# Three fused layers on one core: an earlier first load, a split block of weight products, one transfer for the row maxima, and eight matmuls of zeros ahead of their turn

## What was changed

The first pack of constants is cut in two: a small one (layer-norm matrices and vectors) that ScalarE's queue loads at once, and a second (identity, query, key and value weights) on SyncE's queue behind the first image. ScalarE no longer waits for five fills of GpSimd before it loads its function table, and its twelve copies of the identity into `sel` come after the first layer norm's Exp instead of before its Square. GpSimd no longer fills all of `VT` with zeros. `products` is cut in two, with four maxima pieces between, and stands one piece later. Three transfers for the row maxima become one. Ahead of the turn of the first half's maxima, TensorE issues eight matmuls of zeros into bank `R[:, 0, :]`, which nobody reads before it is overwritten. The lists that interleave the later stages have new entries of the same length.

```diff
-FIRST = {"mean_c": P, "center": P, "vectors": len(VECTORS), "eye": C, "wq": P, "wk": P, "wv": P}
+FIRST = {"mean_c": P, "center": P, "vectors": len(VECTORS)}
+SECOND = {"eye": C, "wq": P, "wk": P, "wv": P}
...
 MAX_AT = (
     (
-        0, 0, 0, 0, 1, 1, 1, 6, 6, 7, 8, 8, 10, 10, 11, 12, 13, 15, 15, 15, 15, 16, 21, 21, 21, 21, 21, 22, 24, 29, 34),
+        0, 0, 1, 1, 2, 3, 4, 4, 6, 7, 7, 7, 7, 10, 10, 13, 13, 15, 16, 18, 18, 18, 18, 18, 18, 18, 18, 25, 29, 29, 33),
...
@@ order_of_stages
-        out += [*pieces[:RELAY_AT], ("relay", 0, h + 1) if h + 1 < H0 else ("products",), *pieces[RELAY_AT:]]
+        out += [*pieces[:RELAY_AT], *([("relay", 0, h + 1), *pieces[RELAY_AT:]] if h + 1 < H0 else [pieces[RELAY_AT], ("products", 0), *pieces[RELAY_AT + 1:], ("products", 1)])]
...
@@ sync
             load_x(0, 1, "x0_in")
-            sp.dma_start(pack["first"][:], a["first"]).then_inc(g["first_in"], 16)
+            sp.dma_start(pack["second"][:], a["second"]).then_inc(g["second_in"], 16)
             sp.dma_start(pack["early"], a["early"]).then_inc(g["early_in"], 16)
...
-                for p in range(PARTS):
-                    sp.dma_start(QX[b % 2][KQ + p:KQ + p + 1, half, :, :].rearrange("o h (t n) -> o (h t) n", n=P),
-                                 mx_part[p * ROWS:(p + 1) * ROWS, :]).then_inc(g["shift_in"], 16)
+                sp.dma_start(QX[b % 2][KQ:KQ + PARTS, half, :, :].rearrange("p h (t n) -> p (h t) n", n=P),
+                             mx_part[:, :]).then_inc(g["shift_in"], 16)
...
@@ gpsimd
             for i in range(2):
-                nc.gpsimd.memset(VT[i][:], 0.0).then_inc(g["pool_fills"], 1)
-            pool.wait_ge(g["pool_fills"], 3)
-            for i in range(2):
                 nc.gpsimd.memset(VT[i][:, :, :, HD:HP], 1.0).then_inc(g["pool_fills"], 1)
...
@@ tensor
             def ln_var(b, which, i):
                 if which == 1 and b < 1:
-                    keep_clock(5)
+                    keep_clock(2)
...
             def max_rows(b, half):
 
+                if (b, half) == (0, 0):
+                    keep_clock(8, xbd16[:, 0, :], R[:, 0, :])
                 pe.wait_ge(g["negmax"], 2 * b + half + 1)
...
-            def products():
-
+            def products(part):
+
+                if part:
+                    return products_u()
                 pe.wait_ge(g["early_in"], 16)
...
                 last.then_inc(g["abd_mm"], 1)
+            def products_u():
                 for h in range(H1):
                     for half in range(2):
                         last = mm(O[half_rows(half), h * C:(h + 1) * C],
...
@@ scalar
+            def rows_of_parts():
+                act.wait_ge(g["sel_zero"], 1)
+                act.wait_ge(g["second_in"], 16)
+                for q in range(2):
+                    for i, r in enumerate(PART_OF_ROW[q]):
+                        last = A(sel[:, q, r, i, :], t["eye"], ACT.Copy)
+                last.then_inc(g["sel_done"], 1)
...
                 A(buf["ln_r"], buf["ln_l"], ACT.Exp, scale=-0.5).then_inc(g["ln_rstd"], 1)
+                if (b, which) == (0, 1):
+                    rows_of_parts()
...
-            act.wait_ge(g["pool_fills"], 5)
+            act.dma_start(pack["first"][:], a["first"]).then_inc(g["first_in"], 16)
+            act.wait_ge(g["pool_fills"], 1)
             nc.scalar.preload_act_table_set("natural_log_exp_and_others")
-            act.wait_ge(g["sel_zero"], 1)
-            act.wait_ge(g["first_in"], 16)
-            for q in range(2):
-                for i, r in enumerate(PART_OF_ROW[q]):
-                    last = A(sel[:, q, r, i, :], t["eye"], ACT.Copy)
-            last.then_inc(g["sel_done"], 1)
```

More of the change, by code:

```diff
@@ L161 @@
     (
-        0, 0, 0, 0, 1, 1, 1, 6, 6, 7, 8, 8, 10, 10, 11, 12, 13, 15, 15, 15, 15, 16, 21, 21, 21, 21, 21, 22, 24, 29, 34),
+        0, 0, 1, 1, 2, 3, 4, 4, 6, 7, 7, 7, 7, 10, 10, 13, 13, 15, 16, 18, 18, 18, 18, 18, 18, 18, 18, 25, 29, 29, 33),
     (
-        39, 39, 39, 39, 46, 46, 48, 48, 49, 51, 51, 51, 53, 55, 55, 55, 58, 59, 60, 61, 61, 63, 63, 68, 68, 68, 68,
-        71, 71, 73, 74, 76, 76, 79, 79),
-    (
-        80, 80, 80, 83, 83, 83, 84, 85, 86, 86, 86, 86, 98, 99, 100, 101, 101, 101, 101, 103, 105, 105, 105, 105, 105,
-        106, 107, 107, 107, 107, 107, 107, 109, 110, 112),
@@ L169 @@
-    (
-        112, 114, 114, 116, 116, 116, 116, 117, 117, 117, 118, 119, 120, 122, 122, 125, 125, 127, 127, 136, 136, 137,
-        137, 137, 137, 138, 143, 143, 146, 146, 147, 147, 147, 149, 151),
-    (
-        154, 155, 157, 157, 160, 163, 163, 163, 164, 167, 168, 169, 170, 171, 172, 172, 172, 181, 181, 185, 185, 185,
-        185, 185, 186, 186, 187, 188, 188, 188, 189, 190, 190, 191, 191),
-    (
-        191, 193, 194, 196, 196, 196, 196, 197, 197, 197, 197, 198, 198, 198, 198, 198, 202, 208, 216, 221, 221, 221,
-        222, 222, 222, 223, 223, 224, 224, 229, 229, 232, 233, 234, 234),
@@ L178 @@
-    (
-        234, 237, 237, 239, 239, 240, 240, 242, 242, 242, 243, 243, 244, 254, 255, 255, 255, 257, 257, 257, 258, 258,
-        260, 261, 261, 262, 262, 262, 266, 266, 267, 268, 271, 271, 271),
+        39, 39, 39, 43, 47, 48, 48, 48, 50, 51, 51, 53, 53, 53, 53, 55, 55, 61, 61, 61, 63, 64, 65, 65, 65, 66, 70,
+        72, 73, 73, 73, 76, 77, 79, 79),
+    (
+        80, 80, 80, 82, 82, 82, 84, 85, 86, 86, 86, 86, 97, 101, 101, 102, 102, 103, 103, 103, 105, 105, 105, 105,
+        105, 106, 107, 107, 107, 107, 107, 107, 108, 112, 112),
@@ new lines @@
+    (
+        112, 114, 114, 114, 114, 114, 115, 115, 116, 117, 117, 118, 121, 123, 125, 125, 127, 127, 134, 134, 135, 136,
+        137, 137, 137, 138, 143, 145, 146, 146, 146, 147, 148, 149, 149),
+    (
+        150, 152, 155, 156, 156, 163, 164, 164, 165, 168, 169, 170, 171, 171, 173, 173, 173, 173, 182, 184, 185, 185,
+        185, 186, 186, 186, 187, 187, 187, 189, 190, 190, 191, 192, 192),
+    (
+        192, 192, 193, 193, 193, 195, 195, 195, 195, 195, 195, 196, 196, 196, 197, 197, 198, 198, 199, 200, 211, 217,
+        217, 217, 217, 217, 221, 221, 224, 229, 229, 231, 233, 234, 235),
@@ L181 @@
+    (
+        238, 238, 239, 239, 240, 240, 240, 242, 243, 243, 243, 243, 253, 254, 256, 257, 257, 257, 257, 258, 258, 258,
+        261, 261, 262, 262, 263, 265, 266, 266, 266, 266, 266, 271, 271),
 )
 LAYER_AT = (
[10 rows of a table removed]
[10 rows of a table added]
 )
 END_AT = (
-    214, 214, 216, 217, 220, 221, 223, 223, 226, 227, 227, 228, 229, 231, 231,
+    214, 215, 218, 218, 220, 221, 221, 222, 225, 227, 227, 229, 229, 231, 231,
 )
 UNIFY_AT = (
-    277, 278, 278, 278, 282, 283, 283, 285, 286,
+    278, 278, 278, 278, 282, 283, 284, 285, 286,
@@ L262, in sem @@
             return ctx.enter_context(nc.semaphore(name))
-        pack = {n: sb("s_" + n, [P, sum(cols.values())]) for n, cols in (("first", FIRST), ("rest", REST))}
+        pack = {n: sb("s_" + n, [P, sum(cols.values())]) for n, cols in (("first", FIRST), ("second", SECOND), ("rest", REST))}
         zs = sb("zs", [P, TG * H1 * TQ])
@@ L271, in build @@
         t = {}
-        for which, cols in (("first", FIRST), ("rest", REST), ("early", EARLY)):
+        for which, cols in (("first", FIRST), ("second", SECOND), ("rest", REST), ("early", EARLY)):
             at = 0
@@ L374, in build @@
         scratch = nc.dram_tensor("qk_scratch", [B, 2, 2, PARTS, HD, H0, HALF], BF16, kind="Internal").ap()
-        names = """x0_in first_in x_in rest_in early_in fills pool_fills unit_sel_done abd_mm gbd_mm abd_done
+        names = """x0_in first_in second_in x_in rest_in early_in fills pool_fills unit_sel_done abd_mm gbd_mm abd_done
             ln_ctr ln_sq ln_var ln_log ln_rstd ln_norm
@@ L656, in _ @@
             for i in range(2):
-                pool.wait_ge(g["pool_fills"], 6 + i)
+                pool.wait_ge(g["pool_fills"], 4 + i)
                 nc.gpsimd.memset(KX[i][KQ:KQ + PARTS, :, :, :], 1.0).then_inc(g["pool_fills"], 1)
-            pool.wait_ge(g["pool_fills"], 8)
+            pool.wait_ge(g["pool_fills"], 6)
             def round_query(b, h):
@@ L732, in project @@
                     keep_clock(8)
+                    pe.wait_ge(g["second_in"], 16)
                     for half in range(2):
@@ L810, in scores @@
                 if j == 0 and h == 0:
-                    pe.wait_ge(g["shift_in"], 16 * PARTS * (2 * b + half + 1))
+                    pe.wait_ge(g["shift_in"], 16 * (2 * b + half + 1))
                 free = ring_free["scores", b, u, h]
@@ L1009, in wx_ @@
                 mm(wx_bank(b, i), t["w_in"], ln_dst(b, 4, i), start=True, stop=True).then_inc(g["wx_mm"], 1)
-            def products():
+            def products(part):
+                if part:
+                    return products_u()
                 pe.wait_ge(g["early_in"], 16)
                 pe.wait_ge(g["rest_in"], 16)
-                pe.wait_ge(g["pool_fills"], 8)
+                pe.wait_ge(g["pool_fills"], 6)
                 pe.wait_ge(g["lay_in"], LAID)
```

(26 more changed lines are left out.)

## What the kernel has to compute

```python
# x: (4, 64, 32, 32); 1024 positions n per image, 64 channels c, heads of 16
x_ln = layernorm(x over c) * ln1_w + ln1_b
q, k, v = split(einsum(x_ln, qkv_w)); q, k, v -> (b, 4, 16, n)
attn = softmax(q k^T / 4)                       # 1024 x 1024 for each of 16 (b, head)
x = x + proj(attn v) + proj_b
x = x + fc2(gelu(fc1(layernorm(x))))            # first layer ends
t = tokens(x); t = t + windowed_attention(layernorm(t))   # 8 heads, window of 32 keys
t = t + recurrence(batchnorm(layernorm(t) @ W.T))         # y = sigmoid(wx_t + y V^T), over 1024 tokens
```

## Baseline

| | |
|---|---|
| measured runs | 461.22, 454.33, 460.96 us; median 460.96 us |
| profiled execution | 458.44 us, span of the trace 456.5 us |
| TensorE busy, matmul | 413.2 us (91%) |
| VectorE busy | 296.7 us (65%) |
| ScalarE busy | 296.3 us (65%) |
| mean granted TensorE clock | 0.972 of full speed |
| first `scores` matmul (L815) starts at | 51.46 us |

### Its profile

How to read it: one execution, slowest core, us unless ns; L and a number is a source line. 1 busy time by engine, 2 the same in 40 slices (tenths; PEclk the granted TensorE clock), 3 DMA queues, 4 the chain that set the end, 5 groups by cost and what they waited for, 6 DMA issues and landing times.

```text
span 456.5 us, 7908 instructions
## 1 busy us (share of the span) xinstructions
PE 413.2 (91%) x3210; PEld 156.6 (34%) x3210; DVE 296.7 (65%) x541; ACT 296.3 (65%) x512; POOL 42.3 (9%) x57
## 2 busy tenths in 40 slices
PE   6787999999999999999999999899999988897893
PEld 2335232322322433232224433232134322453492
DVE  1696795989998746579885556997042644625424
ACT  3442577758788477587876675779977756264551
POOL 9300110003003000012031000000300000100000
PEclk9997699999999999999999999999999999799997
DMA  7300065001810000005500000000000000000003
GB/s 294 99 1 1 3 130 79 12 2 23 183 16 1 14 1 1 1 13 128 81 3 13 1 1 3 12 2 1 1 3 1 0 1 0 3 1 2 1 1 93
DMA packets 7158, 14.02 MB, mean 31 GB/s; under 512 B 1872, under 2 KB 4176, under 8 KB 6992
## 3 DMA queue, kind: packets, MB, share of 16 engines
q1 hardware_dynamic: 7120, 13.50, 12.7%
HBM read 9.20 MB, written 3.41 MB: 28 GB/s over the span
## 4 chain that ended last, share of the span: by engine, by line
PE 63%; ACT 15%; DVE 13%; issue 3%; DMA 3%; POOL 2%; SPq 1%; DVEq 0%; ACTq 0%; POOLq 0%
PE O L830 10%; PE T L815 5%; DVE part_max L1308 5%; PE T L795 5%; ACT z L1169 4%; PE R L815 3%; PE R L727 3%; PE R L999 3%; PE R L886 3%; PE R L795 3%; PE R L960 3%; PE R L721 2%; PE R L987 2%; DMA KX<-qk_scratch 2%; PE R L974 2%
## 5 line engine op out<-in xcount | busy, mean ns | idle before, releaser
L1308 DVE TENSOR_REDUCE part_max<-T 128x1 f32<-128x512 f32 x164 | 105.7, 683 | 23.4 <-PE T L795 23.1
L1146 ACT ACTIVATE probs<-T 128x512 f32<-128x512 f32 x146 | 81.3, 601 | 23.4 <-PE T L815 23.1
L1146 ACT ACTIVATE probs<-R 128x512 f32<-128x512 f32 x110 | 62.2, 599 | 19.2 <-PE R L815 18.9
L830 PE MATMUL O<-probs,VT 128*32 128x512 f32 x512 | 67.6, 603 | 0.3 <-ACT probs L1146 0.2
L1308 DVE TENSOR_REDUCE part_max<-R 128x1 f32<-128x512 f32 x92 | 60.7, 683 | 10.0 <-PE R L795 9.5
L795 PE MATMUL T<-KX,QX 96*128 96x512 bf16 x164 | 57.0, 393 | 4.6 <-DVE part_max L1308 3.0
L815 PE MATMUL T<-QX,KX 99*128 99x512 bf16 x146 | 49.6, 384 | 1.8 <-DVE part_max L1308 1.3
L815 PE MATMUL R<-QX,KX 99*128 99x512 bf16 x110 | 38.1, 382 | 0.6 <-DVE qk_rest L1285 0.4
L672 POOL CAST zs<-z 128x512 bf16<-128x512 f32 x28 | 17.2, 614 | 200.6 <-ACT z L1169 200.6
L795 PE MATMUL R<-KX,QX 96*128 96x512 bf16 x92 | 32.7, 387 | 1.8 <-DMA KX<-qk_scratch 0.9
L1177 ACT ACTIVATE p<-R 128x1024 f32<-128x1024 f32 x14 | 14.3, 1024 | 26.7 <-PE R L960 26.7
(11 more groups left out here) (241 smaller groups left out, 592.8 us busy)
## 6 DMA issues: line engine op xcount, KB each, us to landing
qk_scratch<-qk_part SPq DMA_DIRECT2D x12, 192.0 KB, 3.0
zs<-early SPq DMA_DIRECT2D x1, 2048.0 KB, 8.4
QX<-qk_scratch SPq DMA_DIRECT2D x6, 256.0 KB, 5.4
KX<-qk_scratch SPq DMA_DIRECT2D x6, 256.0 KB, 5.7
result<-probs SPq DMA_DIRECT2D x2, 512.0 KB, 5.1
s_rest<-rest SPq DMA_DIRECT2D x1, 946.0 KB, 11.1
X<-x SPq DMA_DIRECT2D x2, 384.0 KB, 12.6
QX<-qk_scratch SPq DMA_DIRECT2D x6, 128.0 KB, 5.5
```

Source lines behind the costliest of these rows:

```text
L830: last = mm(O[h * HP:(h + 1) * HP, :], VT[b % 2][:, j, h, :], probs[:, u % 2, h, :], start=(j == 0), stop=(j == KT - 1))
L1146: A(probs[:, u % 2, h, :], ring["scores", b, u, h], ACT.Exp, scale=HD ** -0.5).then_inc(g["exp_done"], 1)
L1308: nc.vector.tensor_reduce(part_max[:, row, kh:kh + 1], ring["max_piece", b, half, i], AX_X, ALU.max).then_inc(g["max_red"], 1)
```

## A guess before measuring

No engine is full in the opening; behind it TensorE is the bound. 2.6 + 2.4 + 3 - 0.9 + 0.5 = 7.6 us, with about a microsecond from the new order 8.5 us off 460.96: 452.5 us, range 447 to 457.5.

## Measured

Change in run time: -0.71%.

The changed kernel takes 453.96 us (median of 20 executions, 448.8 to 457.21), against 456.82 us for the kernel before, measured beside it (20 executions, 453.0 to 462.95). The ratio is 0.9929, with a 95% interval from 0.9899 to 0.9958: 0.7% faster, about 3.2 us. The base of 460.96 us that the forecast started from was a median of three, and 4.1 us above that of twenty. In the ratios here executions disturbed by a lower clock are left out; the medians are of all executions.

The account below looks back on a forecast made before the run.

Parts of the forecast that it names:

- The start: First layer norm: its matmul at about 5.0 us and Square at about 6.1 us, 2.6 us saved; moved copies cost nothing.
- The products: Weight products: four maxima pieces ahead of each half win back most of VectorE's 2.65 us idle, 2.4 us.
- The clock: After the products: TensorE's clock kept at 1.00 halves two layer-norm steps and about eight maxima tiles, saving 3 us.
- The zeros: Ahead of the turn of the maxima: 1.7 us of zero matmuls may hold the turn back by about 0.9 us.
- The single transfer: Row maxima: two dropped transfers save up to 1.2 us of issue, partly hidden behind the layer norm, so 0.5 us.
- The new order: Later stages: the new order gives about a microsecond on top of the 7.6 us sum.
- the strongest way to fail: Clock falls during products, zeros run 3.4 us at half clock, new lists put TensorE behind VectorE's later maxima: 461 us.

Follow-up runs that it names:

- second trace of the kernel before: The kernel before, run again with no edit: 457.24 us (10 executions), 1.0006 of before.
- third trace of the changed kernel: The changed kernel, run once more with no edit: 453.16 us, beside one execution of the kernel before at 458.16 us.

## Review

### Why the prediction came close in time and was too high in gain

**The main cause of the measured outcome** is that the opening became about 3 us shorter at full clock, and the rest of the program did not become faster. To see it, take a point that both kernels reach with the same maxima pieces done, the start of image 1's projection. At full clock the kernel before would be there at 48.05 us: 12.78 us to the projection of image 0, 28.72 us on to the turn of the maxima (measured at full clock in the second trace of the kernel before, and within 0.01 us in the kernel with only the start changed), and 6.55 us on (in eight traces without loss there, within 0.03 us). The changed kernel was there at 44.80 us. The difference, 3.25 us, is 2.8 us of start and 0.4 us of products and zeros together; with the 2.3 us that the start brings more usually (below) it is 2.8 us. Measured were 2.9 us between the medians (456.82 and 453.96), 3.2 us by the ratio of 0.9929, and 4.3 us between the medians of a second session (458.02 and 453.77).

On top of that comes the clock, which differs from execution to execution. At the same mean granted clock the changed kernel is about 2 us faster: at 0.986 to 0.987 it took 451.4 to 452.1 us against 453.1 to 453.6, at 0.979 to 0.980 453.5 to 454.3 against 455.6 to 456.6. And its mean clock is higher, 0.981 over its 31 recorded executions against 0.974 over 59 of the kernel before. How much of one session's difference is the shorter path and how much the clock is not told apart more closely than this.

**The base.** The predicted 452.5 us is 1.5 us under the measured 453.96. But the forecast took 8.5 us off 460.96 us, a median of three, and the kernel before takes 456.82 us in twenty executions. A base 4.1 us too high covered most of a gain forecast over 5 us too large. That the time came out close is luck to that extent. Its terms had been priced on one trace of the kernel before, and that one had 13.6 us at half clock in its opening where the next had 6.8 us.

**The start, forecast 2.6 us.** Right: the projection of image 0 began at 9.97 instead of 12.78 us, 2.8 us earlier, and the twelve copies found room in ScalarE's wait, as expected. The other six traces with the new start had it at 10.06 to 11.05 us, where the first layer-norm matmuls took 1.02 to 1.92 us, and the second trace of the kernel before at 13.19 us, so 2.3 us is nearer to the usual. With the start alone changed the kernel took 0.996 of the time (0.9927 to 0.9993), about 1.8 us.

**The products, forecast 2.4 us.** The forecast took VectorE's idle of 2.65 us as a wait that splitting the block of weight products would fill. The mechanism held, and the term was mis-sized. Two traces at full clock, of the unchanged kernel and of the one with the start alone, had 1.14 us in that place: the remaining 1.5 us came of TensorE's clock, which was at half in the products in the first trace. From the projection of image 0 to the turn the split saved 1.2 us where the clock was full (27.55 instead of 28.72 us) and 2.0 us where it was at half for 3.4 us (28.24 instead of 30.23). It does not keep the clock from falling there: it was at half within the products in two of the three traces of the changed kernel, for 3.4 and 6.8 us. The idle of VectorE was read without reading the clock of the same stretch.

**The clock, forecast 3 us.** The mechanism was right, the cause assigned to it only in part, and the size was that of one execution. In all three traces where TensorE had 2.4 us with nothing to do ahead of the turn (the kernel before twice, and with the start alone changed), the granted clock fell from 1.00 to 0.50 shortly before or behind it and stayed there for 3.4, 6.8 and 10.2 us. In all eight where that wait was filled or cut to under 1 us it was 1.00 from the turn to the scores. But the cost was 1.4, 1.8 and 3.1 us (6.79, 7.16 and 8.45 us from turn to scores instead of 5.38), and 3 us was the largest of the three. Nor was half clock in the products reckoned with in the sum: in the changed kernel 3.4 us of it cost 1.55 us and 6.8 us cost 3.0 us up to the turn. The Trainium skill, page "TensorE: Matmul & The Clock Gate", Part 1, says that the array's clock is set by how busy the engine has lately been, and that the watching does not start anew with the kernel, so that the number of slow matmuls at a kernel's start differs from run to run. The traces agree that it differs, here inside the kernel: one program spent 13.6 and 6.8 us at half clock in the same opening. The two levels in that page of the Trainium skill are also the only ones seen, 0.50 and 1.00 in windows that no change falls into.

**The zeros, forecast as a delay of 0.9 us and part of what holds the clock.** The delay is there, 0.73 us at full clock: 28.28 us from the projection of image 0 to the turn with them, 27.55 without. Where the clock had been at half in the products for 3.4 us it was 1.6 us (29.83 against 28.24), most of the 2.0 us that the split brings in that case. The benefit is not there, once the products are split: two traces without zeros had no half clock in the opening, and the split alone had none behind the turn. The two fillers stand in for one another. Added alone to the kernel before, the zeros kept the clock behind the turn at 1.00 and moved the first scores from 51.46 to 48.39 us, with the turn at 43.01 us in both. In the changed kernel they mostly cost: with them out it took 0.988 and 0.990 of the time, against 0.993 and 0.994 with them, though these intervals overlap.

**The single transfer, forecast 0.5 us.** Nothing under the old lists of the later stages: 5.39 us from the turn to the scores with one transfer and 5.38 us with three. In the trace with three, TensorE's weight load for the scores waited last for the transfer, but the matmul itself waited last for VectorE's maxima, as it did with one. Under the new lists, which start the scores 4.57 us behind the turn, three transfers would have landed at about 4.8 us, too late. So the earlier scores may owe something to the single transfer; no run tells the two apart.

**The new order, forecast about 1 us.** The first scores come 0.8 us earlier, 4.57 instead of 5.39 us behind the turn. But the projection of image 1 comes 6.55 us behind the turn either way, with one more scores matmul of 0.38 us done by then. Of the 8.6 us that the first pair of traces shows at the first scores, about 0.8 us is this shift of a landmark: at the projection of image 1 it is 7.65 us (52.45 and 44.80). At the end nothing can be seen: with the old lists put back in the changed kernel it took 452.28 us (0.9877 of before, 0.9807 to 0.9948).

**What is behind the opening.** From the projection of image 1 to the end, less half of the time at half clock between 60 and 440 us, the five traces of kernels built on the old opening need 399.7 to 400.7 us and the six on the changed one 399.7 to 401.2 us. So the later stages neither add to the gain nor clearly take from it.

What the forecast named as the strongest way to fail, that the clock falls during the products all the same, did happen: in the third trace of the changed kernel half clock lasted 6.8 us there and delayed the turn by 3.0 us. It did not cost the whole gain, since the zeros then ran at full clock, and from the projection of image 1 to the end it needed 401.2 us by the reckoning above, at most 1.5 us more than any other trace.

The three parts tried alone, start, split and zeros, gave 0.996, 0.9961 and 0.9963 of the time; multiplied that is 0.988, and the whole change gave 0.993. The intervals are too wide to call that a difference, but the split and the zeros fill the same wait, so their gains are not to be added.

### What to carry to other kernels

Read the granted clock of a stretch before taking an engine's idle time in it as a wait: part of VectorE's 2.65 us was TensorE at half clock. Where the loss of clock varies, one trace of either kernel can be wrong by several microseconds in its opening alone; take two or three, and price the change at full clock first. Measure between points at which both kernels have done the same work: the first scores moved 0.8 us by a change of order that left the next common point, the projection of image 1, where it was. Real work moved into a wait holds the clock as well as zeros do, and once it stands there the zeros only delay what follows, here by 0.7 to 1.6 us.

### What the runs showed of the hardware that was not expected

- The stretches at half clock in these eleven traces were 3.4, 6.8 or 10.2 us long wherever they ended before 440 us, and came in few places: the weight products near 35 us, behind the turn near 43 us, near 290 us, and near 390 us, the last in every trace, for 3.4 us in all three traces of the whole change and for 6.8 or 10.2 us in the others.
- The clock fell within the weight products while TensorE was recorded as busy for 1.00 of 1.00 us, in some executions and not in others of the same program; in the third trace of the changed kernel the microsecond just ahead had TensorE busy for 0.58 of 1.00 us, at full clock. A second trace of the kernel before had 0.60 and 0.66 there and kept its clock, so the runs do not show what decides it.
- The same 3.4 us at half clock within the products cost 0.7 us up to the turn with the products split, 1.5 us with them in one block, and 1.55 us with them split and followed by the zeros.
- The first layer-norm matmuls of the program took 1.02, 1.48 or 1.92 us in executions of the changed kernel, a spread of 0.9 us that passed on to everything up to the first product.
